# Loads reordered, a wider TensorE warm-up, and one weight block split by GpSimd alone

## What was changed

- SyncE loads one subject's index and gathers one half of tile 0's mixing weights; ScalarE gathers the other half.
- ScalarE issues the assignments and the centroids ahead of tile 1, and tiles 3 and 4 a few steps later in its stream.
- GpSimd compares the assignments before its first `lower`.
- SyncE issues B11, B21, B12 and B22 behind tiles 5, 6, 9 and 10 (before: 4, 6, 8 and 9).
- Both halves of B21 are split by GpSimd (before: one by VectorE).
- The nine warm-up matmuls have 512 columns of fp32r (before: 128 of float32), and one more stands behind the last spread of the bias.

```diff
--- before.py
+++ after.py
@@ -16,6 +16,7 @@
 P = 128
 BANK = 512
 WARM_UP = 9
+WARM_BETWEEN = (0, 0, 0, 1)
 
 THRESHOLD = 0.01
 TEMPERATURE = 0.1
@@ -278,25 +279,32 @@
             source = ffn_w[rows * HC * P:(rows + 1) * HC * P, columns * BANK:(columns + 1) * BANK]
             eng.dma_start(w_raw[name][:, :, :], source.rearrange("(c p) o -> p c o", p=P)).then_inc(w_loaded[name], 16)
 
+        def subjects_at_places(engine, first, count):
+            _, values = nc.values_load_multi_w_load_instructions(
+                subj_i[0:1, first:first + count], engines=[engine], min_val=0, max_val=S - 1,
+                skip_runtime_bounds_check_because="subjects are indices of the table")
+            return values
+
+        def gather(eng, i, h, subject):
+            eng.dma_start(mix_w[h * C:(h + 1) * C, i, h * D:(h + 1) * D],
+                          cond_w[bass.ds(subject, 1), :, :].rearrange("a c d -> (a c) d")).then_inc(mix_w_loaded[i], 16)
+
         @block.sync
         def _(sp):
             def subjects_of(first, tiles):
-                _, values = nc.values_load_multi_w_load_instructions(
-                    subj_i[0:1, first * PER:(first + tiles) * PER], engines=[mybir.EngineType.SP], min_val=0, max_val=S - 1,
-                    skip_runtime_bounds_check_because="subjects are indices of the table")
+                values = subjects_at_places(mybir.EngineType.SP, first * PER, tiles * PER)
                 return {first + n: values[n * PER:(n + 1) * PER] for n in range(tiles)}
 
             def load_mix_w(i, of_tile):
                 for h, subject in enumerate(of_tile):
-                    sp.dma_start(mix_w[h * C:(h + 1) * C, i, h * D:(h + 1) * D],
-                                 cond_w[bass.ds(subject, 1), :, :].rearrange("a c d -> (a c) d")).then_inc(mix_w_loaded[i], 16)
+                    gather(sp, i, h, subject)
 
             sp.dma_start(subj_i[:, :], subjects[0, :].partition_broadcast(K)).then_inc(subj_loaded, 16)
             sp.dma_start(x_tile(0)[:, 0:T // 2], x_rows[0:P, 0:T // 2]).then_inc(first_x_loaded, 16)
             sp.wait_ge(subj_loaded, 16)
-            subjects_at = subjects_of(0, 2)
-            load_mix_w(0, subjects_at[0])
-            load_mix_w(1, subjects_at[1])
+
+            gather(sp, 0, 0, subjects_at_places(mybir.EngineType.SP, 0, 1)[0])
+            load_mix_w(1, subjects_of(1, 1)[1])
             for i in range(2, TILES):
                 if i % 2 == 0:
                     subjects_at = subjects_of(i, 2)
@@ -306,14 +314,14 @@
                 if i >= X_BY_ACT:
                     load_x(sp, i)
                 load_mix_w(i, subjects_at[i])
-                if i == 4:
+                if i == 5:
                     load_w(sp, "B11")
                 if i == 6:
                     sp.wait_ge(assign_ready, 1)
                     load_w(sp, "B21")
-                if i == 8:
+                if i == 9:
                     load_w(sp, "B12")
-                if i == 9:
+                if i == 10:
                     sp.wait_ge(bias_spread, 4)
                     load_w(sp, "B22")
 
@@ -492,11 +500,12 @@
                 a12 = y_half(2 * s, 1)
                 pool.tensor_tensor(a12, a12, y_half(2 * s, 0), ALU.subtract).then_inc(s_made["S4"], 1)
 
-            lower(pool, 0, y_lo_even)
             pool.wait_ge(assign_loaded, 16)
             pool.tensor_scalar(one_hot_assign[:, :], assign_i[:, :], number[:, 0:1], None, ALU.is_equal).then_inc(assign_ready, 1)
+            lower(pool, 0, y_lo_even)
             for i in range(2, 8, 2):
                 lower(pool, i, y_lo_even)
+            split_w(pool, "B21", 0)
             split_w(pool, "B21", 1)
             lower(pool, 8, y_lo_even)
 
@@ -570,8 +579,9 @@
             for n in range(2):
                 act.dma_start(cond_b_sb[n * S:(n + 1) * S, :], cond_b.rearrange("s a d -> s (a d)")).then_inc(cond_b_loaded, 16)
             act.dma_start(x_tile(0)[:, T // 2:T], x_rows[0:P, T // 2:T]).then_inc(x_loaded[0], 16)
+            act.dma_start(assign_i[:, :], assignments[0, :].partition_broadcast(K)).then_inc(assign_loaded, 16)
+            act.dma_start(cent_raw, centroids.rearrange("p c k -> p (c k)")).then_inc(cent_loaded, 16)
             load_x(act, 1)
-            act.dma_start(cent_raw, centroids.rearrange("p c k -> p (c k)")).then_inc(cent_loaded, 16)
 
             def upper(i):
                 act.wait_ge(y_kept, i + 1)
@@ -604,17 +614,18 @@
                 part = slice(2 * h, 2 * h + 2)
                 act.activation(w_hi[name][:, part, :], w_raw[name][:, part, :], ACT.Copy).then_inc(w_rounded[name], 1)
 
+            act.wait_ge(subj_loaded, 16)
+            gather(act, 0, 1, subjects_at_places(mybir.EngineType.Activation, 1, 1)[0])
             bias_from_psum(0)
 
             load_x(act, 2)
             bias_from_psum(1)
-            load_x(act, 3)
             bias_from_psum(2)
             bias_from_psum(3)
-            load_x(act, 4)
+            load_x(act, 3)
             act.wait_ge(cent_loaded, 16)
             act.activation(cent_parts[:, :, 0, :], cent_raw.rearrange("p (c k) -> p c k", k=K), ACT.Copy).then_inc(cent_hi_ready, 1)
-            act.dma_start(assign_i[:, :], assignments[0, :].partition_broadcast(K)).then_inc(assign_loaded, 16)
+            load_x(act, 4)
             upper(0)
             upper(1)
             upper(2)
@@ -878,7 +889,6 @@
                 lower(dve, i + 1, y_lo_odd)
                 if i == 6:
                     split_w(dve, "B11", 1)
-                    split_w(dve, "B21", 0)
             split_w(dve, "B12", 0)
             split_w(dve, "B12", 1)
             add_cond_bias(10)
@@ -1111,10 +1121,16 @@
                 product(p, s, bank_of(p, s)).then_inc(product_done, 1)
 
             pe.wait_ge(ones_ready, 2)
-            for _ in range(WARM_UP):
-                pe.matmul(ps_score[:, 0:P], ones_rows[:, :].bitcast(F32), ones_rows[:, :].bitcast(F32), start=True, stop=True)
+            def keep_busy(times):
+
+                for _ in range(times):
+                    pe.matmul(mix_banks[1][0][:, :], ones_rows[:, :], ones_rows[:, :].unsqueeze(1).to_broadcast([P, BANK // P, P]),
+                              start=True, stop=True)
+
+            keep_busy(WARM_UP)
             for q in range(4):
                 spread_bias(q)
+                keep_busy(WARM_BETWEEN[q])
             pe.wait_ge(mix_w_zeroed, PER)
             pe.wait_ge(mix_w_loaded[0], 16 * PER)
             pe.wait_ge(first_x_loaded, 16)
```

## The program it belongs to

```python
# x: (32, 64, 1024), subjects: (32,), cond weights: (32, 64, 64)
w, b = weights[subjects], biases[subjects]
y = jnp.einsum('bct,bcd->bdt', x, w) + jnp.transpose(b, (0, 2, 1))

rows = y.reshape(-1, 1024)                            # 2048 rows
dots = softmax(rows @ centroids.T / 0.1, axis=-1)     # 64 centroids
hits = dots > 0.01
query_sel = any(hits, axis=1)
cluster_sel = any(hits, axis=0)
row_sel = cluster_sel[assignments]                    # 1024 columns
dense = rows @ weight.T + bias                        # 1024 x 1024 weight
out = x + where(query_sel[:, None] & row_sel[None, :], dense, 0).reshape(x.shape)
```

## Where the time went without the edit

| what | value |
|---|---|
| median of 3 runs | 225.24 us (224.94 to 225.33) |
| profiled execution | 225.35 us, span 223.6 us |
| TensorE busy | 216.2 us (97%) |
| VectorE busy | 166.5 us (74%) |
| GpSimd busy | 124.2 us (56%) |
| ScalarE busy | 65.9 us (29%) |
| TensorE's mean granted clock | 0.991 |

### Its profile

How to read it: one execution, slowest core, us unless ns; L and a number is a source line. 1 busy time by engine, 2 the same in 40 slices (tenths; PEclk the granted TensorE clock), 3 DMA queues, 4 the chain that set the end, 5 groups by cost and what they waited for, 6 DMA issues and landing times.

```text
span 223.6 us, 3196 instructions
## 1 busy us (share of the span) xinstructions
PE 216.2 (97%) x1164; PEld 185.8 (83%) x1164; DVE 166.5 (74%) x224; ACT 65.9 (29%) x100; POOL 124.2 (56%) x91
## 2 busy tenths in 40 slices
PE   8899998999999999999999999999999999999993
PEld 7699997898888988898778888888888888888882
DVE  7177999997659528985479599958986588569574
ACT  2434573552011016144236222222222222222100
POOL 1049335300000000508894999989997997997424
PEclk9699999999999999999999999999999999999999
DMA  5996999920000000010202101994485247126703
GB/s 174 359 271 209 390 346 386 367 95 0 0 0 1 3 0 0 0 36 14 94 3 91 49 0 47 310 292 153 142 269 203 78 150 272 63 63 226 248 29 141
DMA packets 17182, 31.15 MB, mean 139 GB/s; under 512 B 4176, under 2 KB 4432, under 8 KB 17168
## 3 DMA queue, kind: packets, MB, share of 16 engines
q1 hardware_dynamic: 15552, 27.28, 36.1%
q10 hardware_dynamic: 1616, 3.69, 4.8%
HBM read 22.57 MB, written 8.39 MB: 138 GB/s over the span
## 4 chain that ended last, share of the span: by engine, by line
PE 84%; DMA 4%; DVE 3%; POOL 3%; SPq 3%; issue 2%; ACT 0%; DVEq 0%
PE bank L1104 51%; PE bank L1089 20%; PE bank L1020 7%; PE ps_score_t L1039 4%; DMA mix_w<-cond_w_dram 4%; POOL one_hot_assign L497 2%; SPq L291 1%; DVE bias_rows L728 1%; POOL y_lo L440 1%; PE ps_score L1050 1%; SPq L274 1%; PE ps_score L1104 1%; DVE y_all L736 1%; DVE mix_w L715 1%; ACT y_hi L581 0%
## 5 line engine op out<-in xcount | busy, mean ns | idle before, releaser
L440 POOL TENSOR_TENSOR y_lo<-y_all,y_hi 128x1024 fp32r<-128x1024 f32 x7 | 17.1, 2441 | 76.1 <-ACT y_hi L581 76.1
L464 POOL TENSOR_TENSOR y_lo<-y_all,y_hi 128x512 fp32r<-128x512 f32 x32 | 46.1, 1445 | 10.5 <-ACT y_hi L678 10.2
L678 ACT ACTIVATE y_hi<-y_all 128x512 fp32r<-128x512 f32 x32 | 20.2, 632 | 63.3 <-PE bank L1104 59.8
L1104 PE MATMUL bank<-t_hi,y_hi 128*128 128x512 f32 x96 | 37.5, 390 | 0.0
L1104 PE MATMUL bank<-t_lo,y_hi 128*128 128x512 f32 x96 | 37.3, 389 | 0.0
L1104 PE MATMUL bank<-t_hi,y_lo 128*128 128x512 f32 x96 | 37.3, 389 | 0.0
L1020 PE MATMUL bank<-mix_w,y_all 128*128 128x128 f32 x256 | 32.9, 286 | 2.0 <-DMA mix_w<-cond_w_dram 1.2
L1020 PEld LDWEIGHTS bank<-mix_w,y_all 128*128 128x128 f32 x256 | 31.5, 200 | 2.9 <-DMA mix_w<-cond_w_dram 1.5
L581 ACT ACTIVATE y_hi<-y_all 128x1024 fp32r<-128x1024 f32 x16 | 17.0, 1060 | 40.1 <-DVE y_all L736 22.0
L1104 PE MATMUL bank<-B_hi,y_hi 128*128 128x512 f32 (+1 forms) x72 | 27.8, 387 | 0.0
L1104 PE MATMUL bank<-B_lo,y_hi 128*128 128x512 f32 (+1 forms) x72 | 27.6, 383 | 0.0
(11 more groups left out here) (112 smaller groups left out, 380.1 us busy)
## 6 DMA issues: line engine op xcount, KB each, us to landing
out_dram<-y_all SPq DMA_DIRECT2D x25, 256.0 KB, 2.8
y_all<-x_dram SPq DMA_DIRECT2D x11, 512.0 KB, 8.9
y_all<-x_dram SPq DMA_DIRECT2D x18, 256.0 KB, 3.3
b_raw<-ffn_w_dram SPq DMA_DIRECT2D x4, 1024.0 KB, 7.5
y_all<-x_dram ACTq DMA_DIRECT2D x4, 512.0 KB, 4.9
more<-x_dram SPq DMA_DIRECT2D x7, 256.0 KB, 3.2
x_parked<-x_dram SPq DMA_DIRECT2D x4, 256.0 KB, 4.6
mix_w<-x_dram SPq DMA_DIRECT2D x3, 256.0 KB, 3.2
```

What stands on the lines that cost most here:

```text
L440: eng.tensor_tensor(y_lo[i // 2 % 2][:, k, :, :], y_all[:, i, :, :], y_hi[i // 2 % 2][:, k, :, :].bitcast(F32), ALU.subtract).then_inc(sig ...
L464: pool.tensor_tensor(lo, left_source(product), hi.bitcast(F32), ALU.subtract).then_inc(left_lo, 1)
L678: act.activation(left_parts(product)[0], left_source(product), ACT.Copy).then_inc(left_hi, 1)
L1104: mm = pe.matmul(bank[:, columns], a[:, c, :], b[:, c, columns], start=(c == 0 and m == 0), stop=(c == HC - 1 and m == 2))
```

## Timing with the edit

The edit cost 1.8% of the run time.

| what | before | after |
|---|---|---|
| median | 225.29 us (224.94 to 226.06, 4 runs) | 229.11 us (228.29 to 230.88, 4 runs) |
| profiled execution | 225.35 us, span 223.6 us | 229.51 us, span 227.7 us |
| start of the first plain product | 39.10 us | 43.20 us |
| from there to the end of the span | 184.5 us | 184.5 us |

The ratio is 1.0176, 95% interval 1.013 to 1.0221: the kernel became 3.8 us slower. The last two rows of the table say where to look. Behind the first plain product both kernels take the same 184.5 us (223.6 - 39.10 and 227.7 - 43.20), so all of the 4.1 us between the two spans arises ahead of it.

What follows compares the result with a forecast made beforehand. TensorE, busy 97% of the span, was taken to bound the kernel. Clock 1.8, earlier start 0.5 and tile 9's wait 1.0 sum to 3.3 us off: 225.24 - 3.3 = 221.9 us, range 220.8 to 223.9.

Steps and rivals of the forecast that it cites:

- Its fallback for a clock that falls all the same: Ahead of tile 0: if the clock still falls there, about 1.5 us is left of the gain, 223.7 us; no chance given.
- this move: Ahead of the first product: VectorE loses one of two splits taking 4.53 us; alone worth nothing, GpSimd has idle time.
- Its slower case: Loads ahead of tile 1 make tiles 1 and 2 late, GpSimd's splits hold the first product: 226.2 us; slower 0.05.
- 0.5 us off for an earlier start: Tile 0's mix: its two gathers leave from two queues, so it starts earlier, estimated at 0.5 us.
- The term: Tile 0's sixteen mixing matmuls: the clock stays up more often than not, 3.61 - 1.78 = 1.8 us off.
- Closing the hole in the loads: Loads from 20 to 24 us: with the assignments first, the hole at DMA share 0.66 closes; this load part gives 1.0 us.
- the wait of 0.98 us for tile 9's weights: TensorE at 35.12 us: B12 no longer stands ahead of these weights, so the wait goes, 1.0 us off.
- it looked at B21: VectorE's splits ahead of the product: they would end at 40.14 us against a need near 41.9 us.
- only the time ahead of the first plain product counts: TensorE waits for almost nothing after that product begins near 39.1 us; what moves that start moves the end.

## Looking back

### Why the prediction was wrong

The forecast was 221.9 us, 3.3 us faster; the kernel took 229.11 us, 3.8 us slower. Its fallback for a clock that falls all the same, 223.7 us, missed too. The cause has two parts of about equal size, and both can be read in VectorE's stream. Its timelines in the kernel before and in the kernel after have these lines for tile 7's lower part (start us, us, engine, line, operation):

```profile
34.46 1.23 DVE L440 TENSOR_TENSOR y_lo<-y_all,y_hi 128x1024 fp32r<-128x1024 f32 x1
```

```profile
36.44 3.32 DVE L448 TENSOR_TENSOR y_lo<-y_all,y_hi 128x1024 fp32r<-128x1024 f32 x1
```

VectorE came to it 2.0 us later (36.44 - 34.46), as the kernel's start was late. From there to the end of its next subtraction, the split that completes the weight block B11, it took 6.66 us (36.44 to 43.10) and not 4.54 us (34.46 to 39.00), 2.1 us more, as GpSimd held it up. Together that is the 4.1 us by which the first plain product started later.

**GpSimd's two splits of B21 in a row held VectorE up.** The prediction gave this move no price, on the ground that GpSimd had idle time. This is its main miss. Its slower case, 226.2 us, did have the two splits, one behind the other on GpSimd, hold the first product, but as late work of GpSimd's; that they would slow VectorE's own work on B11 stands nowhere in it. A subtraction of VectorE and one of GpSimd did not run side by side but in turns: VectorE's took 3.32 and 3.41 us beside GpSimd's two, and 1.22 us where GpSimd was idle. VectorE's second one completes the weight block B11, which the first plain product needs at its start; it ended at 43.10 us and the product started at 43.20, against 39.10 us before. With the first half of B21 given back to VectorE and nothing else changed, the product started at 40.49 us (0.6 us of that gain came from an earlier start of VectorE's work in that execution) and the kernel took 227.01 instead of 229.11 us; in a second pair of kernels, both with tile 0's two gathers on SyncE's queue, the same edit took 229.09 us down to 227.28. So this part is worth about 2 us (by the ratios to the kernel before, 1.0176 against 1.0056 and 1.014 against 1.0046, it is 2.7 and 2.1 us). The clue lay in the profile before: VectorE's two splits there take 4.53 us together, and alone such a split takes 1.21 us; the 2.1 us too much stood beside GpSimd's split of B21's other half. The Trainium skill, "SBUF — State Buffer", section "Who interferes with whom", says that a VectorE instruction with two SBUF inputs contends with a GpSimd instruction that reads SBUF; all of the traces here agree, 3.3 to 3.4 us against 1.2.

**The new order of the loads made tile 0 late.** The prediction took 0.5 us off for an earlier start, since the two gathers of tile 0's mixing weights (16 KB each) were issued from two queues; its slower case had the new order delay tiles 1 and 2, not tile 0. The gathers were issued at nearly the same times as before (3.87 us and 4.52 us) and landed later, at 9.0 and 9.3 us. With this order alone in the kernel before, tile 0's mix started at 9.67 instead of 7.81 us and the kernel took 227.17 us against 225.45 us, 1.7 us more. The landings of the kernel before (out and in, queue, KB each, us from issue to landing), of the stretches from 2.6 and from 3.8 us:

```profile
y_all<-centroids_dram ACTq DMA_DIRECT2D x1, 256.0 KB, 4.8
...
mix_w<-cond_w_dram SPq DMA_DIRECT2D x1, 16.0 KB, 3.3
```

and of the kernel after, of the stretch from 3.8 us and the one behind it:

```profile
y_all<-x_dram ACTq DMA_DIRECT2D x1, 512.0 KB, 5.6
mix_w<-cond_w_dram SPq DMA_DIRECT2D x1, 16.0 KB, 5.1
...
mix_w<-cond_w_dram ACTq DMA_DIRECT2D x1, 16.0 KB, 4.8
```

Before, the centroids were issued at 2.61 us and landed at 7.4; the gathers were issued at 3.92 and 4.6 and landed at 7.2 and 7.7, and tile 0's mix started at 7.81. After, tile 1 was issued at 3.32 us and landed at 8.9; the gathers were issued at 3.87 and 4.52 and landed at 9.0 and 9.3. So in these traces 16 KB landed about when the bulk issued just ahead of them had landed, whichever queue they used, and behind tile 0 there was now 1 MB of it (assignments, centroids, tile 1) and not 768 KB (tile 1, centroids). Besides, the rate fell to 162 GB/s from 5 to 6 us, against 406 before. As an estimate from these rates, the 256 KB more are 0.6 us of the 1.8 us by which the first gather landed later, and the fall of the rate is as much again. What made the rate fall is open: all seven traces with the assignments first have such a stretch between 5 and 7 us (149 to 236 GB/s), and the kernel before has one from 12 to 14 us (184 and 183 GB/s), while its own load of the assignments is under way. That this load is slow in itself is a rival that no run here rules out. With the gather back on SyncE's queue the time did not change (229.09 us), and with the assignments read from 64 rows little (226.84 us); with tile 1 issued behind the gathers the loss of 1.7 us was gone (225.53 us), though in the one trace of that kernel, of its slowest execution, tile 0's mix still started at 8.87 us. So the order as the cause of this part is shown, and the way by which it delays the gathers only in part. The Trainium skill, "DMA: Bandwidth & Descriptors", section "Queues, rings and completion order", says that a DMA's semaphore increment lands only after every earlier write of that DMA engine, across its queues. The landings lie close to that but not strictly in order, as the first gather of the kernel before landed at 7.2 us and the centroids issued ahead of it at 7.4; no run here looked at single DMA engines.

**The clock was not kept.** The prediction had 1.8 us for it. TensorE was idle for 1.95 us ahead of tile 0 (0.79 before), the granted clock fell to 0.50 all the same and stayed there longer, and tiles 0 and 1 took 6.66 us together against 5.38 in the kernel before:

```profile
7.81 5.38 PE L1020 MATMUL bank<-mix_w,y_all 128*128 128x128 f32 x32 [0.79 <-issue]
```

The term had the wrong sign, +1.3 us, and hung on the start being early. It is no third part of the loss: it lies within the 2.0 us by which VectorE came late to tile 7. Whether the wider warm-up keeps the clock up with an early start no run here tells.

**Closing the hole in the loads gave nothing.** The hole closed (DMA share 1.04 against 0.66) and the wait of 0.98 us for tile 9's weights went, as said. But VectorE's split of B11 in the kernel before starts at 35.61 us and takes 3.39, so it ends at 39.00 us, 0.10 us ahead of the product at 39.10; the score ahead of the product on TensorE ends at 39.08 (37.17 + 1.91). Two chains ended together there, and the prediction followed one. On VectorE it looked at B21, needed in the middle of the product, and not at B11, needed at its start. With the loads' order alone the wait at tile 9 was replaced by one of 1.2 us for this split.

That only the time ahead of the first plain product counts was right: behind it all nine traces have 184.3 to 184.7 us.

### What to carry to other kernels

An idle engine isn't a free one: before work with two inputs is moved from VectorE to GpSimd, look at what VectorE does at that moment, and compare the duration of one form with and without GpSimd beside it. In these traces a small load that everything waited for was about as late as the bulk issued ahead of it, on either queue; so try issuing the bulk behind it. And when a wait is to be removed, look for the second condition of the same instruction, and when that one is met.

### What was not expected of the hardware

The granted clock of the profile can miss a low stretch. In the kernel after with tile 0's gathers back on SyncE's queue and B21's first half back on VectorE it reads 1.00 throughout, yet tile 0's sixteen matmuls took 3.77 us, where later ones took 1.79 us. Most of them took 0.42 us each, as in the kernel after at a granted clock of 0.50. Its chain of waits:

```profile
9.77 3.77 PE bank L1028 x16
...
21.82 1.79 PE bank L1028 x16
```

and its stretch (columns as above):

```profile
8.00:12.00 4.00, 2.27 (x11) 2.27 (x11) 0.00 (x0) 0.63 (x2) 2.33 (x1) 1.00 1.05 376
```

The kernel before with the new order of loads and the assignments read from 64 rows shows the same: it reads 1.00 throughout, and tiles 0 and 1 took 5.86 us. The duration of a known group of matmuls is thus the surer reading of the clock.
